# Three-part splits made on one engine, first-stage tiles reordered, ones sent from DRAM, and unread matmuls ahead of the gate seeds

**Trace summary.** The page is one execution under the profiler, slowest core; times in us unless marked ns, Lnnn a source line. Parts: engine busy times, 40 slices in busy tenths (PEclk is TensorE's granted clock), DMA queues, the critical chain, the costliest instruction groups (busy, mean ns, idle before and its releaser), DMA issues.

```text
span 553.1 us, 19834 instructions
## 1 busy us (share of the span) xinstructions
PE 454.2 (82%) x7585; PEld 341.5 (62%) x7585; DVE 329.8 (60%) x1719; ACT 221.2 (40%) x985; POOL 62.2 (11%) x114
## 2 busy tenths in 40 slices
PE   6596899958887499999999999999999986655544
PEld 3252588523455377778888887887788864543433
DVE  3134263166643278898787888756666765555553
ACT  3534543334103145422555553356565333333331
POOL 8000012002010010102011010120101011101000
PEclk9877955998655589999999999999999995555556
DMA  8583969292939910110000100100011101100002
GB/s 255 100 77 116 144 83 141 37 118 91 112 69 107 118 14 25 24 34 16 3 5 24 26 5 23 26 3 5 24 24 26 23 2 37 42 2 1 2 2 76
DMA packets 33051, 28.49 MB, mean 52 GB/s; under 512 B 8433, under 2 KB 31021, under 8 KB 32957
## 3 DMA queue, kind: packets, MB, share of 16 engines
q1 hardware_dynamic: 32669, 27.09, 29.2%
q0 software_dynamic: 288, 0.15, 0.1%
HBM read 18.87 MB, written 7.85 MB: 48 GB/s over the span
## 4 chain that ended last, share of the span: by engine, by line
PE 57%; issue 17%; DVE 11%; ACT 8%; DMA 4%; POOL 1%; SPq 1%; DVEq 0%; POOLq 0%; ACTq 0%
PE pG L1032 11%; PE pG L1015 7%; PE pV L930 4%; PE pP L863 4%; PE pS L913 3%; PE pG L993 3%; PE pS L953 3%; DMA xin<-scr_q 3%; DVE pA L1577 2%; PE pP L745 2%; PE pA L745 2%; DVE w_rec L1571 2%; PE pS L907 2%; PE pS L801 1%; ACT pA L1253 1%
## 5 line engine op out<-in xcount | busy, mean ns | idle before, releaser
L1032 PE MATMUL pG<-H,wh_parts 128*128 128x8 f16 x3060 | 129.1, 168 | 45.8 <-ACT H L1258 37.8
L1032 PEld LDWEIGHTS pG<-H,wh_parts 128*128 128x128 f16 x3060 | 113.4, 99 | 68.9 <-ACT H L1258 55.0
L1253 ACT ACTIVATE pA<-pG 128x16 f32<-128x16 f32 x256 | 43.0, 168 | 150.6 <-PE pG L1032 122.5
L1571 DVE SCALAR_TENSOR_TENSOR w_rec<-Hf,leak,w_rec 128x8 f32<-128x8 f32 x512 | 97.8, 233 | 0.0
L1577 DVE TENSOR_TENSOR_SCAN pA<-pA,w_rec 128x32 f32<-128x32 f32 x256 | 58.9, 230 | 61.0 <-ACT pA L1253 57.3
L1258 ACT ACTIVATE H<-pA 128x16 f16<-128x16 f32 x256 | 47.2, 184 | 84.8 <-DVE pA L1577 84.8
L1564 DVE TENSOR_TENSOR H<-Hf,H 128x16 f16<-128x16 f32 x255 | 48.6, 190 | 53.0 <-ACT Hf L1265 51.3
L1015 PE MATMUL pG<-wh_parts 128*128 128x256 f16 (+2 forms) x474 | 74.1, 266 | 0.0
L1403 DVE CUSTOM_DVE_ANT_0 masked<-pP,causal_qk 128x193 bf16<-128x193 f32 (+1 forms) x128 | 48.8, 382 | 10.0 <-PE pP L863 9.4
L660 POOL TENSOR_SCALAR w_rec<-xT 128x128 f32<-128x128 f32 x32 | 21.0, 677 | 290.1 <-ACT Hf L1265 213.2
L1212 ACT ACTIVATE region<-pS 128x512 f32<-128x512 f32 x80 | 48.2, 603 | 0.1
(11 more groups left out here) (236 smaller groups left out, 635.3 us busy)
## 6 DMA issues: line engine op xcount, KB each, us to landing
Kst<-scr_k SPq DMA_DIRECT2D x24, 258.0 KB, 10.4
scr_k<-region SPq DMA_DIRECT2D x8, 387.0 KB, 3.2
Qst<-scr_q SPq DMA_DIRECT2D x12, 256.0 KB, 13.7
att_inv<-scr_inv SPq DMA_DIRECT2D x48, 64.0 KB, 2.1
out<-region SPq DMA_DIRECT2D x8, 256.0 KB, 2.2
scr_q<-Qst SPq DMA_DIRECT2D x4, 384.0 KB, 3.5
xin<-scr_q SPq DMA_DIRECT2D x6, 256.0 KB, 9.4
xin<-in_x SPq DMA_DIRECT2D x2, 512.0 KB, 3.9
```

Source lines behind the costliest of these rows:

```text
L1032: last = pe.matmul(dst, wh_parts[:, w, k, m * P:(m + 1) * P], part[:, prev, k * B:(k + 1) * B], start=False, stop=True, skip_group_check=True)
L1253: act.activation(gate[:, t % 2, :, 1], pG[:, g % 2, st * STEP:(st + 1) * STEP], ACT.Tanh, scale=unscale).then_inc(s["gate_ready"], 1)
L1571: dve.scalar_tensor_tensor(pair[:, c, 1], Hf[:, prev, c], leak[:, k:k + 1], pair[:, c, 0], ALU.mult, ALU.add).then_inc(s["q_ready"], 1)
```

**Starting point.**

| what | before |
|---|---|
| time, median of 3 runs (lowest, highest) | 547.88 us (547.47, 550.32) |
| profiled execution: its own time, its span | 554.98 us, 553.1 us |
| mean granted TensorE clock | 0.821 |
| busy: TensorE, VectorE, ScalarE, GpSimd | 82%, 60%, 40%, 11% |

**Task.**

```
qkv = x @ c_attn_w + c_attn_b
k = concat([cond @ uk_w.T + uk_b, k_word]); v = concat([cond @ uv_w.T + uv_b, v_word])
scores = q k^T / 4, causal (kj <= qi + 1), + mask
x = x + softmax(scores) v @ c_proj_w + c_proj_b
# recurrence, h starts as cond, one step per position:
gate = sigmoid(h @ Wh.T + x_t @ Wz.T + b)
h = tanh(h * (1 - alpha) + gate * x_t)
out = x + all h
```

**Modification.** All three steps of a split after the high part (rest, middle part, low part) are issued on VectorE at the tile itself; ScalarE no longer makes the middle part. In list X the tiles of x for positions 128 to 255 move up between the image value's weight, its product and the value tiles, and the two copies of the first quarter's values follow the last of them. The rows of ones are first stored to a DRAM scratch, and the later transfers of ones read that; ScalarE waits for that one store instead of all five transfers. The wait for empty banks ahead of quarter 0's turned probabilities stands behind one more score product. Sixteen 256-column matmuls into an unread part of pG stand ahead of the seeds of the first gates.

```
--- before.py
+++ after.py
@@ -234,13 +234,14 @@
         scr_img = dram("scr_img", [3, E, B], BF16)
         scr_den = dram("scr_den", [2, 4, 512], F32)
         scr_inv = dram("scr_inv", [2, 4, 512], F32)
+        scr_ones = dram("scr_ones", [3, 2 * GS * STEP], BF16)
         scr_mask = dram("scr_mask", [3, TB, B * KP], BF16)
 
         names = """in_x0a in_x0b in_x1 in_cond
             in_uk in_attn_k in_attn_q in_attn_v in_bias in_v_bias in_uv in_rec in_mask in_proj consts
             tile_full act_tiles dve_tiles kq_hi kq_mid kq_rest kq_low kq_stored0 kq_stored1 q_stored1 q_stored2 q_stored3
             img_hi img_rest_s img_mid img_low img_stored img_stacked img_placed
-            mask_p mask_stored mask_stacked0 mask_stacked1 ones_k0 ones_k1 ones_q1 ones_q2 ones_q3
+            ones_stored mask_p mask_stored mask_stacked0 mask_stacked1 ones_k0 ones_k1 ones_q1 ones_q2 ones_q3
             stack_k0 stack_k1 stack_k2 stack_k3 stack_q1 stack_q2 stack_q3
             ring_full ring_read shift_step shift_sent
             score_full prob_ready raw_copied pv_full img_full_s img_prob raw_ready den_stored den_sent den_inverted
@@ -269,8 +270,8 @@
 
         TILES_A = (x_tiles(0)[:EC] + [("cond", (), "act")] + kq_tiles("k", 0)[:EC] + x_tiles(0)[EC:]
                    + [("qn", (0, m, 0), "act") for m in range(EC)] + [("uk", (), "act"), ("kimg", (), "act")])
-        TILES_X = (kq_tiles("k", 0)[EC:] + query_tiles(1) + [("uv", (), "act"), ("vrow", (), "act")] + v_tiles(0)
-                   + [("vimg", (), "dve")] + x_tiles(1) + kq_tiles("k", 1)[:EC])
+        TILES_X = (kq_tiles("k", 0)[EC:] + query_tiles(1) + [("uv", (), "act")] + x_tiles(1)[:EC] + [("vrow", (), "act")]
+                   + x_tiles(1)[EC:] + v_tiles(0) + [("vimg", (), "dve")] + kq_tiles("k", 1)[:EC])
         TILES_B = (kq_tiles("k", 1)[EC:] + [("top", (), "dve")] + query_tiles(2)
                    + [("wh", (), "act"), ("wz", (), "act"), ("bg", (), "act")] + query_tiles(3) + v_tiles(1))
         TILES = TILES_A + TILES_X + TILES_B
@@ -475,7 +476,8 @@
 
 
             def ones(dst, name):
-                src = ones_rows[:, None, 0:dst.shape[2]]
+                sp.wait_ge(s["ones_stored"], 16)
+                src = scr_ones[:, None, 0:dst.shape[2]]
                 sp.dma_start(dst, src.to_broadcast(list(dst.shape))).then_inc(s[name], 16)
 
             ones_n = 2 * GS * STEP
@@ -535,6 +537,7 @@
             sp.dma_start(V0[QT:K1, 0:B * H * VD].rearrange("o (b h c) -> o b h c", b=B, h=H),
                          vrow.rearrange("b (h c) -> b h c", c=32)[:, :, 0:VD]).then_inc(s["vrow_placed"], 16)
             sp.wait_ge(s["consts"], CONSTS)
+            sp.dma_start(scr_ones, ones_rows).then_inc(s["ones_stored"], 16)
             for j in range(4):
                 sp.dma_start(w_proj[32 * j:32 * j + D], proj_w.rearrange("(g j d) n -> j d g n", g=G, j=4)[j]
                              ).then_inc(s["in_proj"], 16)
@@ -962,11 +965,12 @@
             first_scores(1)
             for n in range(len(TILES_A), FIRST_B):
                 first_stage(n)
-            for n in range(FIRST_B - BANKS, FIRST_B):
-                wait_tile_empty(pe, n)
             for r in range(ROUNDS):
                 if r + 2 < ROUNDS:
                     first_scores(r + 2)
+                if r == 0:
+                    for n in range(FIRST_B - BANKS, FIRST_B):
+                        wait_tile_empty(pe, n)
                 first_turn(r)
                 if r:
                     first_values(r - 1)
@@ -1016,6 +1020,9 @@
                               wh_parts[:, 0, 0, 0:min(cols, 256)], start=False, stop=True, skip_group_check=True)
                     cols -= 256
 
+            pe.wait_ge(s["ring_read"], RING_LATE)
+            pe.wait_ge(s["wh_split"], 3)
+            fill(1, 16 * 256)
             first_gates()
 
 
@@ -1156,27 +1163,16 @@
                     act.wait_ge(s["k0_ready"], 2 * EC)
                     act.sem_inc(s["act_tiles"], 1)
 
-            def middle(i):
-                act.wait_ge(s["kq_rest"], i + 1)
-                act.activation(part_of(i, 1), rest_of(i), ACT.Copy).then_inc(s["kq_mid"], 1)
-
             def stages(first, last):
-
-                split = None
                 for n in range(first, last):
-                    if TILES[n][2] == "act":
-                        first_stage(n)
-                        if split is not None:
-                            middle(split)
-                        split = SPLIT_OF.get(n)
+                    first_stage(n)
                     if n == len(TILES_A):
                         first_weights(0)
                     if n == len(TILES_A) + 1:
                         first_weights(1)
-                    if TILES[n][0] == "x" and TILES[n][1] in ((1, 0, 1), (1, 1, 1)):
-                        copy_v0(TILES[n][1][1])
-                if split is not None:
-                    middle(split)
+                    if TILES[n][0] == "vimg":
+                        copy_v0(0)
+                        copy_v0(1)
 
             def first_weights(r):
                 p = P0[:, r % 2].rearrange("p j b k -> p (j b k)")
@@ -1260,8 +1256,7 @@
                     if g >= 2:
                         act.wait_ge(s["y_ready"], EC * (g - 1))
                     else:
-                        for name in ("ones_k0", "ones_k1", "ones_q1", "ones_q2", "ones_q3"):
-                            act.wait_ge(s[name], 16)
+                        act.wait_ge(s["ones_stored"], 16)
                 act.activation(Hf[:, t % (2 * GS), :], arg[:, t % 2, :, 1], ACT.Tanh).then_inc(s["h_full"], 1)
                 if t in EXP_AT:
                     weights(*EXP_AT[t])
@@ -1316,6 +1311,11 @@
                         dve.wait_ge(s["kq_low"], i)
                     dve.tensor_tensor(rest_of(i), full_of(i), part_of(i, 0), ALU.subtract
                                       ).then_inc(s["kq_rest"], 1)
+                    dve.wait_ge(s["kq_rest"], i + 1)
+                    dve.tensor_copy(part_of(i, 1), rest_of(i)).then_inc(s["kq_mid"], 1)
+                    dve.wait_ge(s["kq_mid"], i + 1)
+                    dve.tensor_tensor(part_of(i, 2), rest_of(i), part_of(i, 1), ALU.subtract
+                                      ).then_inc(s["kq_low"], 1)
                 elif kind == "kimg":
                     dve.wait_ge(s["img_hi"], 2 * EC)
                     dve.tensor_tensor(img_rest[:], img_full[:], parts_img[:, 0], ALU.subtract
@@ -1347,12 +1347,6 @@
                     dve.tensor_tensor(w[1], whT[:].rearrange("p k e -> p (k e)"), w[0], ALU.subtract
                                       ).then_inc(s["wh_split"], 2)
 
-            def low(i):
-                dve.wait_ge(s["kq_rest"], i + 1)
-                dve.wait_ge(s["kq_mid"], i + 1)
-                dve.tensor_tensor(part_of(i, 2), rest_of(i), part_of(i, 1), ALU.subtract
-                                  ).then_inc(s["kq_low"], 1)
-
             def row_tops():
 
                 dve.wait_ge(s["in_rec"], 16)
@@ -1488,17 +1482,11 @@
                 dve.reciprocal(inv0[:, r % 2], sum0[:, r % 2]).then_inc(s["p0_inv"], 1)
 
             def stages(first, last):
-
-                split = None
                 for n in range(first, last):
                     if n >= FIRST_B:
                         for r in ring_beside_tile(n - FIRST_B):
                             ring(r)
-                    if split is not None and TILES[n][2] == "act":
-                        low(split)
-                        split = None
                     first_stage(n)
-                    split = SPLIT_OF.get(n, split)
                     if n == len(TILES_A) - 1:
                         first_max(0)
                         first_max(1)
```

More of the change, by code:

```diff
@@ L1348, in first_stage @@
                                       ).then_inc(s["wh_split"], 2)
[L1350 to L1354, removed]
             def row_tops():
```

**After the run.** New time over old: 0.9628, so faster.

| | before | after |
|---|---|---|
| time, median of 4 runs each (lowest, highest) | 549.1 us (547.47, 554.13) | 534.1 us (529.05, 540.67) |
| ratio, 95% interval | | 0.9628 (0.9516 to 0.974) |
| profiled execution: time, span | 554.98, 553.1 us | 529.05, 527.2 us |
| mean granted TensorE clock of the profiled execution | 0.821 | 0.853 |

In a later set of runs the medians were 553.82 us (7 runs) and 535.56 us (4 runs). A ratio here is of fast runs alone (it leaves out runs more than 1.5% above the fastest of their kernel), while a median is of all runs.

The account below looks back on a forecast made before the run. The first 200 us were taken as bound in turn by ScalarE, TensorE at a low clock, and transfers. Terms -4 - 3 - 8.8 - 1.6 + 3.6 - 3.5 summed to about -17 us, so 531 us, between 522 and 541.

Parts of the forecast that it names:

- the early low part and its transfers: Recurrence's start: last query's low part about 20 us earlier, transfers directly behind the stacked keys, saving 8.8 us.
- both waits at the recurrence's start: ScalarE's 3.74 us idle for the ones and TensorE's 5.05 us for quarter 2's stacked queries; both should go.
- The middle parts on ScalarE: Lists A to B: 0.64 us each on the chain of waits; taking them off ScalarE gives perhaps 3 us.
- The tile order: List X: new order hides most of 2 us at 61 to 69 us, about 2 more around the image value.
- The unread matmuls: Ahead of the first gates' seeds: 16 matmuls at 0.23 us cost 3.6 us; a sooner clock rise may repay it.
- The issue gap of 3.28 us: Beside the same traffic at the recurrence's start: the gap shrinks perhaps by half, counted as 1.6 us.
- a rival: Quarter 0's attention and list B: low clock costs about 12 us more, ending near 552 us; slower by over 0.5%: 0.05.
- a small gain: Seeds and early steps: a sooner rise of the clock may give back the unread matmuls' cost, counted as 3.5 us.

**Why the prediction was right in its time and wrong in its main reason.**

The forecast was 531 us, between 522 and 541; measured were 534.1 us for 549.1. The main cause of the gain is that the middle parts moved from ScalarE to VectorE: with that alone, and even with the last query's low part left late, the kernel took 540.55 us where the kernel before took 553.82 (ratio 0.9793, 0.9705 to 0.988). The rest of the change brought it to 535.56 us on the same chip. At equal granted clock (a fit over 47 runs; ± is a 95% interval) the moved parts are about half of the whole: 7.3 ± 1.8 of 14.4 ± 1.4 us.

- **The step that failed: the early low part and its transfers, put at 8.8 us.** The prediction said that with the last query's low part made 20 us sooner, the transfers behind it would follow the stacked keys and both waits at the recurrence's start (5.05 us for the stacked queries, 3.74 for the ones) would go. With that low part alone moved ahead, the kernel took 555.44 us for 553.82 (ratio 0.9974, 0.9863 to 1.0085). The two waits did go. But the store of the low part took 10.9 us to land beside the stacked keys, where it had taken 3.1, so the transfers went out only 10 us sooner; and then they ran beside the shift rows (three rows of quarter 1's queries), and TensorE waited 7.74 us for those. In the changed kernel it is the same: the shift rows are issued at 139.36 us, land with a median of 14.0 us where it was 2.3, and TensorE stands 9.19 us. In a profiled execution of the changed kernel with the wait for empty banks put back ahead of quarter 0's attention, the shift rows went first; then TensorE waited 6.26 us for the stacked queries and 2.70 in an issue gap. The wait changes its name more than its length. TensorE's idle time between step 0 and step 10 (length of that window less TensorE's busy time in it) shows it:

| kernel | window, us | busy | idle |
|---|---|---|---|
| before | 166.12 to 196.10 | 18.41 | 11.6 |
| before, last query's low part early | 165.98 to 197.37 | 17.73 | 13.7 |
| changed kernel | 145.83 to 170.12 | 14.90 | 9.4 |
| changed kernel, wait for empty banks put back | 139.40 to 164.42 | 15.96 | 9.1 |

  The transfers were followed up to the wait they released, and not to how long their store would take to land or what they would collide with.

- **The middle parts on ScalarE, put at 3 us net: the mechanism right, the size too small.** The prediction counted 0.64 us for each on the chain of waits. At two of TensorE's stops the trace before shows what else they cost, a hand-over: ScalarE stood idle for VectorE's rest (1.14 and 1.36 us), made the part (0.63), and only then copied the tile TensorE needed. With the splits alone on VectorE these stops fell from 4.42 to 2.14 us and, ahead of the image value's product, from 5.19 to 1.96; the time at equal clock fell by 9.0 us (± 1.8), and with the last low part left late by 7.3 (± 1.8). The move also issues the middle and low parts of the other tiles earlier; no run separates that from ScalarE's relief. VectorE paid less than the 0.7 us counted for each: its copy took 0.43 us where it ran undisturbed, in its timeline after:

```profile
13.63 0.43 DVE L1315 CAST region<-region 128x512 bf16<-128x512 f32 x1
```

- **The tile order, put at 4 us: about right.** With the moved value copies and the moved wait for empty banks, but nothing else, it gave 3.2 us (± 1.7) at equal clock; the times, 551.53 us for 555.15, do not show it (ratio 0.9952, 0.9863 to 1.0042). The stop ahead of the image value's product fell from 5.19 to 3.73 us there, and that of 2.10 us ahead of quarter 0's attention went. Together with the moved splits the three stops of 4.42, 5.19 and 2.10 us in the first 70 us became 2.17, 1.10 and none.

- **The unread matmuls, put at 3.6 us of cost and 3.5 given back: 1.9 of cost, and no return shown.** The price was taken from rows at the low clock. In the changed kernel the clock was at full speed there, and they took 1.91 us. Seeds and first gates took 2.24 us for 3.92, but 2.23 with the splits alone, where no unread matmuls stand. The changed kernel was not run without them, so whether they help the steps behind is open. The issue gap of 3.28 us, counted at half, is gone in the changed kernel's profile, but it was 2.70 us with the wait for empty banks put back and 5.96 with the low part early alone.

- **The clock: named as a rival and as a small gain, it moves as much time as a term of the sum, and not steadily.** Quarter 0's attention, between the end of list X and the first projection, before and after (window, its length, TensorE's busy us; the granted clock is third from the end):

```profile
69.00:103.40 34.40, 33.12 (x428) 27.03 (x426) 15.63 (x27) 16.22 (x32) 6.35 (x6) 0.60 0.68 91
```

```profile
56.00:82.60 26.60, 23.79 (x428) 19.52 (x426) 16.26 (x30) 15.83 (x32) 6.34 (x6) 0.87 0.90 104
```

  The work is the same; the 7.8 us between them go with the clock, 0.60 against 0.87. Over all runs the mean clock was 0.841 after and 0.819 before, and 0.01 of it is worth 2.9 us. At equal clock the whole change gives 14.4 us (± 1.4); of the 15.0 us from 549.1 to 534.1 this leaves 0.6 to the clock, and 3.9 of the 18.3 us from 553.82 to 535.56, the later set of runs. That the clock can be won directly is not shown: filling the gaps of the kernel before with unread matmuls put quarter 0's attention at clock 1.00 and the projection 12.1 us sooner, and the time was 555.04 us for 555.15, because the clock was low in the steps instead (0.62 for 0.78 in the first 32).

- **That the sum came out is luck: its errors cancelled.** Of the 8.8 and 1.6 us put on the transfers and the issue gap, the changed kernel shows 2.2 us less idle of TensorE in the first ten steps, and the early low part alone gained nothing. The moved splits gave 7 to 9 us instead of 3. What is left at equal clock, 2 to 4 us, belongs to the ones from DRAM, the unread matmuls and what the parts do to each other; these were not run apart.

Open: why the mean clock of the kernels with moved splits is higher (0.840 and 0.842 with them alone, 0.819 before); how much the ones from DRAM give; and what would shorten the wait at the recurrence's start, since with the shift rows ahead of the stacked queries TensorE waited for those instead.

**What to carry to other kernels.**

When two engines hand a small part back and forth, the cost can be larger than the part: it is also the wait that each hand-over puts into an in-order engine ahead of work that a third one needs: follow what stands behind the wait in that engine's queue. Before counting a transfer's wait as won, look at what else will use the DMA engines in the stretch it moves into, and who will wait then. And where the mean clock differs from run to run, compare kernels at equal clock as well before giving a difference a cause; where the change is meant to act on the clock, that comparison hides it, and only profiles of several executions can show it.

**What the runs showed of the hardware that was not expected.**

Like stops of TensorE were followed by unlike clocks. A stop of 2.10 us ahead of quarter 0's attention was followed by the low level (1.2 GHz) for 26 us, from 72 to 98 us, in the kernel before, although TensorE was busy 33.1 of 34.4 us. In the kernel with only the splits moved, a stop of 2.08 us at the same place was followed by full clock (2.4 GHz) until 88 us. The kernel with the splits moved and the last low part late does the same work up to the end of this stretch, and there a stop of 2.09 us was followed by the low level again. The stretch in these two kernels:

```profile
64.40:92.50 28.10, 21.59 (x428) 17.43 (x428) 14.93 (x28) 14.67 (x30) 6.34 (x6) 0.92 0.85 109
```

```profile
58.70:95.40 36.70, 36.19 (x429) 29.68 (x429) 15.62 (x28) 15.82 (x30) 6.35 (x6) 0.53 0.71 92
```

So the clock of a stretch in one profiled execution does not belong to the kernel alone; each is one execution, on two chips. With the tile order alone there was no stop of over 1.0 us, and the clock was at its low level from 70 to 106 us. The Trainium skill, "TensorE: Matmul & The Clock Gate", section "What's actually happening", says that the low state is the default and that activity releases it. The return to full clock after 98 us in the kernel before, late in the busy stretch, agrees with it; that the 26 us ahead of it were busy and slow does not follow from it.

Transfers issued from another engine's queue were not spared: the three shift rows of 16 KB, issued by GpSimd, took 2.3 us to land in the kernel before, when the stacked queries issued by SyncE were not yet on their way, and 14.0 us beside them in the changed kernel (median time from issue to landing):

```profile
Qst<-shift_parts POOLq DMA_DIRECT2D x3, 16.0 KB, 2.3
```

```profile
Qst<-shift_parts POOLq DMA_DIRECT2D x3, 16.0 KB, 14.0
```

The Trainium skill, "DMA: Bandwidth & Descriptors", section "Issuing engines are not separate DMA queues", says that transfers run on the same DMA engines whichever engine started them; the 14.0 us for 2.3 agree with it.
